# A sandwich of attention and gated FFN on one core: Gelu split into value and later rounded copy, the last batch in halves, the first loads and all queue orders changed

## Chip, cores and metric

The kernel runs on one core of a Trainium2 chip. Its time is device microseconds of an execution, the median over the runs shown.

## What is computed

For 16 batches of 512 rows with 128 features, all float32 (cut from the reference):

```
x = x + layernorm(attention(layernorm(x)))
x = x + layernorm(ffn(layernorm(x)))
attention(x) = softmax((x * w_lhs) @ (x * w_rhs).T) @ x
ffn(x): h = silu(x @ w1.T * s1) * (x @ w2.T * s2)
        h = gelu(h @ h1.T * sh1);  h = gelu(h @ h2.T * sh2)
        return h @ w3.T * s3
```

The hidden width is 512; the weight matrices are ternary, the column scales s are not.

## The kernel before

A batch is one tile: 128 partitions by 4 row tiles. The hidden layers are kept turned, hidden index on partitions, in four chunks m = 0 to 3 of 128x512. A float32 operand is multiplied as two rounded parts: a high part (`hA_hi`, `hB_hi`, `hC_hi`, `e_hi`) and the rest (`hA_lo` and so on), each against the exact rounded weight, so that each pair (m, k) of a hidden layer is two matmuls of 512 columns.

For one batch the stages are these, with the lines of the profile. TensorE (PE) turns the normalised x (`turn_x`, L284), makes four score banks (`scores`, L279), subtracts the row maxima (`shift`, L306) and multiplies the exponentials with x (`attend`, L319 to L321, 12 matmuls for each of four blocks). ScalarE (ACT) writes the exponential twice, in float32 and rounded (`softmax`, L1271 and L1272), and VectorE (DVE) takes the difference `e_lo` (L1806). Normalisations are DVE statistics and one GpSimd (POOL) power (L2497). The FFN follows on four PSUM banks `hid_bank0` to `hid_bank3`: `gated` (L279), Silu (L1289), product `hA` (L1888), its high part (L1294) and low part (L1894); layer 1 (L348), `gelu1`; layer 2, `gelu2`; layer 3 into `score_bank2`; then `scale_y` (L1314), `turn_y` (L284), normalise (L1821) and add (POOL, L2523). Three activation tables (Exp, Silu, Gelu) are loaded in turn (L1331).

`gelu1` writes the value `hB` (L1301) and at once, from it, the scaled rounded `hB_hi` (L1303); only then does it tell PE that the bank is free and DVE that it may make `hB_lo` (L1899). `gelu2` evaluates the Gelu twice from the bank, as `hC` (L1308) and rounded `hC_hi` (L1309); POOL makes `hC_lo` (L2518).

```
nc.scalar.activation(hB[:, m, :], hid_bank[m][:, :], ACT.Gelu, scale=sh1_scaled[:, m:m + 1]).then_inc(hB_ready[m], 1)
act.wait_ge(hB_ready[m], b + 1)
nc.scalar.mul(hB_hi[:, m, :], hB[:, m, :], b_scale[:, 0:1]).then_inc(gelu1_done[m], 1)
```

Every engine runs a list written out by hand, a call for each stage of each batch, in its `start`, `step(i)` and `finish`; inside a layer the order of its pairs follows tables such as `ORDER1`. Three to four batches are in flight: in `step(i)` PE works on scores of batch i, the gated product and layer 1 of i-2, layer 2 of i-3. An engine runs its list strictly in order, so a wait holds all behind it. All transfers are on SP's queue. At the start PE runs `keep_warm` matmuls of constants (L290) between its first stages.

## Time and profile before

| | |
|---|---|
| median of 3 runs | 492.51 us (492.2 to 493.72) |
| the profiled execution, its own time | 493.23 us |
| its span, first to last instruction | 491.0 us |
| PE busy | 456.8 us (93%) |
| DVE, ACT busy | 417.0 us (85%), 413.6 us (84%) |
| POOL busy | 253.4 us (52%) |
| chain that ended last | PE 34%, ACT 31%, DVE 22%, issue 5%, POOL 4% |

Busy shares are means over a start of some 45 us, a long middle in which all batches overlap, and an end in which the last batch runs alone; they have to be read by stage. A matmul's busy time overlaps the next one's: of 512 columns it shows 0.38 us, while its neighbours start 0.216 us apart.

### The profile page before, as it was taken

How to read it: one execution, taken by the hardware profiler on the slowest of the kernel's cores; microseconds unless marked ns; L12 is line 12 of the kernel's file. 1: busy time of each engine (PE TensorE's matmuls, PEld its weight loads, DVE VectorE, ACT ScalarE, POOL GpSimd, SP SyncE). 2: the span in 40 equal slices, each digit the busy share in tenths (PEclk: the TensorE clock that was granted, in tenths of full speed). 3: DMA queues.
4: the chain of work that ended last, by engine and by line, in shares of the span. 5: the costliest groups of instructions: out<-in, count | busy, mean ns of one | idle time of the engine just before them, and what ended most of it. 6: DMA issues, size and time to landing. Idle time of an engine off the chain costs nothing.

```text
span 491.0 us, 8141 instructions
## 1 busy us (share of the span) xinstructions
PE 456.8 (93%) x2619; PEld 258.0 (53%) x2619; DVE 417.0 (85%) x1228; ACT 413.6 (84%) x715; POOL 253.4 (52%) x269
## 2 busy tenths in 40 slices
...
DMA packets 22554, 16.01 MB, mean 33 GB/s; under 512 B 17648, under 2 KB 17648, under 8 KB 22512
## 3 DMA queue, kind: packets, MB, share of 16 engines
...
q8 instruction: 23, 0.38, 0.3%
q14 instruction: 19, 0.16, 0.1%
...
## 4 chain that ended last, share of the span: by engine, by line
PE 34%; ACT 31%; DVE 22%; issue 5%; POOL 4%; DMA 2%; POOLq 0%; SPq 0%; ACTq 0%; DVEq 0%
PE hid_bank L348 16%; PE hid_bank L279 7%; ACT hB_hi L1303 6%; ACT hB L1301 5%; ACT e_hi L1272 5%; PE score_bank L279 5%; ACT exps L1271 4%; ACT L1331 4%; PE score_bank L348 4%; DVE hB_lo L1899 3%; DVE row_max L1849 3%; DVE hA L1888 3%; ACT hC L1308 2%; DVE x2n L1821 2%; ACT hC_hi L1309 2%
## 5 line engine op out<-in xcount | busy, mean ns | idle before, releaser
L348 PE MATMUL hid_bank<-hB_hi,h_hi 128*128 128x512 f16 x256 | 97.3, 380 | 8.6 <-DVE hB_lo L1899 6.9
L2518 POOL TENSOR_TENSOR hC_lo<-hC,hC_hi 128x512 fp32r<-128x512 f32 x64 | 81.3, 1289 | 40.9 <-ACT hC_hi L1309 40.8
L348 PE MATMUL hid_bank<-hA_hi,h_hi 128*128 128x512 f16 x256 | 97.5, 381 | 1.7 <-DVE hA L1888 1.6
L348 PE MATMUL hid_bank<-hA_lo,h_hi 128*128 128x512 f16 x256 | 97.0, 379 | 0.0
L348 PE MATMUL hid_bank<-hB_lo,h_hi 128*128 128x512 f16 x256 | 97.0, 379 | 0.0
L2483 POOL TENSOR_SCALAR ln_x_var_eps<-ln_x_mean_var 128x4 f32<-128x4 f32 x32 | 11.4, 358 | 119.9 <-DVE ln_x_mean_var L1816 118.8
L1899 DVE SCALAR_TENSOR_TENSOR hB_lo<-hB,b_scale,hB_hi 128x512 f16<-128x512 f32 x64 | 52.3, 823 | 18.3 <-ACT hB_hi L1303 18.2
L279 PE MATMUL hid_bank<-x2T,g_hi 128*128 128x512 f16 x256 | 63.9, 381 | 2.5 <-DVE hA L1888 1.2
L1308 ACT ACTIVATE hC<-hid_bank,sh_scaled 128x512 f32<-128x512 f32 x64 | 44.4, 694 | 20.4 <-PE hid_bank L348 20.2
L1331 ACT ACT_TABLE_LOAD x44 | 56.5, 1283 | 1.5 <-PEq L2726 0.7
L1888 DVE SCALAR_TENSOR_TENSOR hA<-hid_bank,s_scaled,gate 128x512 f32<-128x512 f32 x64 | 46.6, 746 | 8.2 <-ACT gate L1289 7.5
L1271 ACT ACTIVATE exps<-score_bank 128x512 f32<-128x512 f32 x64 | 39.5, 617 | 16.5 <-PE score_bank L306 16.3
L348 PEld LDWEIGHTS hid_bank<-hB_hi,h_hi 128*128 128x128 bf16 x256 | 24.9, 97 | 49.3 <-DVE hB_lo L1899 19.1
L319 PE MATMUL score_bank<-xn_hi,e_hi 128*128 128x129 f16 x256 | 47.2, 225 | 1.1 <-ACT e_hi L1272 0.9
L1303 ACT ACTIVATE hB_hi<-hB,b_scale 128x512 f16<-128x512 f32 x64 | 46.2, 722 | 2.1
L1289 ACT ACTIVATE gate<-hid_bank,columns 128x512 f32<-128x512 f32 x64 | 42.4, 682 | 6.4 <-PE hid_bank L279 6.4
L321 PE MATMUL score_bank<-xn_hi,e_lo 128*128 128x129 f16 x256 | 47.2, 225 | 0.0
L320 PE MATMUL score_bank<-xn_lo,e_hi 128*128 128x128 f16 x256 | 47.2, 224 | 0.0
L1294 ACT CAST hA_hi<-hA 128x512 f16<-128x512 f32 x64 | 39.1, 614 | 9.2 <-DVE hA L1888 9.1
L1849 DVE TENSOR_REDUCE row_max<-score_bank 128x1 f32<-128x512 f32 x64 | 42.7, 682 | 3.9 <-PE score_bank L279 3.8
L1894 DVE TENSOR_TENSOR hA_lo<-hA,hA_hi 128x512 f16<-128x512 f32 x64 | 44.4, 702 | 0.5 <-ACT hA_hi L1294 0.3
L1309 ACT ACTIVATE hC_hi<-hid_bank,sh_scaled 128x512 fp32r<-128x512 f32 x64 | 44.4, 694 | 0.0
...
## 6 DMA issues: line engine op xcount, KB each, us to landing
x_in<-x_dram SPq DMA_DIRECT2D x16, 256.0 KB, 2.8
out_dram<-y_out SPq DMA_DIRECT2D x16, 256.0 KB, 2.0
...
w_raw<-weights_dram SPq DMA_DIRECT2D x1, 256.0 KB, 4.0
x2T<-x_split SPq DMA_TRANSPOSE x16, 3.1
columns<-columns_dram SPq DMA_DIRECT2D x1, 9.5 KB, 5.6
```

Source lines behind the costliest of these rows:

```text
L279: mm = nc.tensor.matmul(out, lhs, rhs, start=(n == 0), stop=(n == len(pairs) - 1))
L319: nc.tensor.matmul(mix(t), hi, x_hi, start=(j == BLOCKS[b][0] and t % 2 == 0), stop=False, skip_group_check=True)
L348: mm = nc.tensor.matmul(bank[:, :], lhs, rhs, start=(k == order[0] and n == 0), stop=(k == order[-1] and n == len(pairs) - 1))
L1271: nc.scalar.activation(exps[:, j, :], score_bank[j][:, :], ACT.Exp)
L1303: nc.scalar.mul(hB_hi[:, m, :], hB[:, m, :], b_scale[:, 0:1]).then_inc(gelu1_done[m], 1)
L1308: nc.scalar.activation(hC[:, m, :], hid_bank[m][:, :], ACT.Gelu, scale=scale)
L1309: nc.scalar.activation(hC_hi[:, m, :], hid_bank[m][:, :], ACT.Gelu, scale=scale).then_inc(gelu2_done[m], 1)
L1331: nc.scalar.activation(table_loader[:, column:column + 1], ones[:, 0:1], function)
L1849: nc.vector.tensor_reduce(row_max[:, j:j + 1], score_bank[j][:, :], AX.X, ALU.max).then_inc(max_ready[j], 1)
L1888: nc.vector.scalar_tensor_tensor(hA[:, m, :], hid_bank[2 * (m % 2) + 1][:, :], s2_scaled[:, m:m + 1], gate[:, m, :], ALU.mult, ALU.mult).t ...
L1899: nc.vector.scalar_tensor_tensor(hB_lo[:, m, :], hB[:, m, :], b_scale[:, 0:1], hB_hi[:, m, :], ALU.mult, ALU.subtract).then_inc(hB_lo_read ...
L2518: nc.gpsimd.tensor_tensor(hC_lo[:, m, :], hC[:, m, :], hC_hi[:, m, :].bitcast(f32), ALU.subtract).then_inc(hC_lo_ready[m], 1)
```

## The change

`gelu1` becomes two calls, the Gelu (which now frees the bank) and `high_B`; `gelu2` becomes the Gelu and `high_C`, which rounds `hC` from SBUF instead of evaluating a second time. The two can stand apart in ACT's list. For the last batch, layer 2, Gelu, layer 3 and everything after run in two halves of 256 columns, on half banks; there DVE instead of POOL takes `hC_lo` and adds the residual, and the store is two transfers. SP loads x of batch 0 and the columns before any weight. All five lists and the order tables are written in a new order.

```diff
 def gelu1(b, m):
-    nc.scalar.activation(hB[:, m, :], hid_bank[m][:, :], ACT.Gelu, scale=sh1_scaled[:, m:m + 1]).then_inc(hB_ready[m], 1)
-    act.wait_ge(hB_ready[m], b + 1)
-    nc.scalar.mul(hB_hi[:, m, :], hB[:, m, :], b_scale[:, 0:1]).then_inc(gelu1_done[m], 1)
+    nc.scalar.activation(hB[:, m, :], hid_bank[m][:, :], ACT.Gelu, scale=sh1_scaled[:, m:m + 1]).then_inc(gelu1_done[m], 1)
+def high_B(b, m):
+    act.wait_ge(gelu1_done[m], b + 1)
+    nc.scalar.mul(hB_hi[:, m, :], hB[:, m, :], b_scale[:, 0:1]).then_inc(hB_hi_ready[m], 1)
 def gelu2(b, m):
-    nc.scalar.activation(hC[:, m, :], hid_bank[m][:, :], ACT.Gelu, scale=scale)
-    nc.scalar.activation(hC_hi[:, m, :], hid_bank[m][:, :], ACT.Gelu, scale=scale).then_inc(gelu2_done[m], 1)
+    nc.scalar.activation(hC[:, m, :], hid_bank[m][:, :], ACT.Gelu, scale=sh2_scaled[:, m:m + 1]).then_inc(gelu2_done[m], 1)
+def high_C(b, m):
+    act.wait_ge(gelu2_done[m], b + 1)
+    nc.scalar.copy(hC_hi[:, m, :], hC[:, m, :]).then_inc(hC_hi_ready[m], 1)
+def gelu2_part(m, h):
+    act.wait_ge(h2_mm[2 * h + m // 2], LAST + 1)
+    nc.scalar.activation(hC[:, m, cols], half_bank(m, h), ACT.Gelu, scale=scale)
+    nc.scalar.activation(hC_hi[:, m, cols], half_bank(m, h), ACT.Gelu, scale=scale).then_inc(gelu2_done[m], 1)
...
+def half_bank(m, h):
+    return hid_bank[2 * h + m // 2][:, m % 2 * HALF:(m % 2 + 1) * HALF]
+def low_C_part(m, h):      # DVE
+    dve.wait_ge(gelu2_done[m], LAST + h + 1)
+    minus(hC_lo[:, m, cols], hC[:, m, cols], hC_hi[:, m, cols].bitcast(f32)).then_inc(hC_lo_ready[m], 1)
...
 # SP
+load_x(0)
+load_columns()
 load_weights(2)
-load_x(0)
+load_weights(0)
 load_weights(5)
-load_weights(0)
-load_columns()
...
 # PE, last batch
+layer3_part(general, 2, 1)
+turn_y_part(0)
+layer3_part(general, 3, 1)
+turn_y_part(1)
...
 # PE, start
 attend(0, 2)
+keep_warm(8)
 gather_low()
...
-keep_warm(10)
+spread_maxima()
 pe.wait_ge(att_n_ready, 1)
 scores(1, 0)
...
 # ACT, last batch
+gelu2_part(0, 0)
+gelu2_part(1, 0)
+gelu2_part(3, 0)
+gelu2_part(2, 0)
+gelu2_part(1, 1)
+gelu2_part(0, 1)
+gelu2_part(2, 1)
+gelu2_part(3, 1)
+scale_y_part(0)
+scale_y_part(1)
```

The three places of the lists that matter here follow. The first is ACT in the middle, batch 6, from its first Gelu on. Before:

```order
L1301 ACTIVATE hB<-hid_bank1,sh1_scaled 128x512
L1303 ACTIVATE hB_hi<-hB,b_scale 128x512
L1301 ACTIVATE hB<-hid_bank0,sh1_scaled 128x512
L1303 ACTIVATE hB_hi<-hB,b_scale 128x512
L1301 ACTIVATE hB<-hid_bank3,sh1_scaled 128x512
L1303 ACTIVATE hB_hi<-hB,b_scale 128x512
L1278 ACTIVATE sum_eps<-score_bank0 128x2
L1278 ACTIVATE sum_eps<-score_bank1 128x2
L1301 ACTIVATE hB<-hid_bank2,sh1_scaled 128x512
L1303 ACTIVATE hB_hi<-hB,b_scale 128x512
```

The same batch after the change:

```order
L1371 ACTIVATE hB<-hid_bank1,sh1_scaled 128x512
L1371 ACTIVATE hB<-hid_bank0,sh1_scaled 128x512
L1375 ACTIVATE hB_hi<-hB,b_scale 128x512 x2
L1371 ACTIVATE hB<-hid_bank3,sh1_scaled 128x512
L1371 ACTIVATE hB<-hid_bank2,sh1_scaled 128x512
L1375 ACTIVATE hB_hi<-hB,b_scale 128x512
L1348 ACTIVATE sum_eps<-score_bank0 128x2
L1348 ACTIVATE sum_eps<-score_bank1 128x2
L1375 ACTIVATE hB_hi<-hB,b_scale 128x512
```

The Gelus stand in pairs ahead of their rounded copies. The second place is DVE in the same stretch of a middle step, from the last `hA_lo` to `x2_split`. Before:

```order
L1894 TENSOR_TENSOR hA_lo<-hA,hA_hi 128x512
L1806 TENSOR_TENSOR e_lo<-exps,e_hi 128x512 x4
L1810 BN_STATS ln_y_stats<-score_bank3 128x6 x4
L1816 BN_AGGR ln_y_mean_var<-ln_y_stats 128x2 x4
L1816 BN_AGGR ln_x1_mean_var<-ln_x1_stats 128x2 x4
L1899 SCALAR_TENSOR_TENSOR hB_lo<-hB,b_scale,hB_hi 128x512 x2
L1821 TENSOR_SCALAR x2n<-x1,ln_x1_mean_var,ln_x1_rstd 128x128 x4
L1899 SCALAR_TENSOR_TENSOR hB_lo<-hB,b_scale,hB_hi 128x512 x2
L1821 TENSOR_SCALAR y_out<-score_bank3,ln_y_mean_var,ln_y_rstd 128x128 x4
L1806 TENSOR_TENSOR x2_split<-x2n,x2_split 128x512
```

After the change:

```order
L2108 TENSOR_TENSOR hA_lo<-hA,hA_hi 128x512
L2030 BN_AGGR ln_x1_mean_var<-ln_x1_stats 128x2 x4
L2024 BN_STATS ln_y_stats<-score_bank3 128x6 x4
L2020 TENSOR_TENSOR e_lo<-exps,e_hi 128x512 x3
L2030 BN_AGGR ln_y_mean_var<-ln_y_stats 128x2 x4
L2020 TENSOR_TENSOR e_lo<-exps,e_hi 128x512
L2035 TENSOR_SCALAR x2n<-x1,ln_x1_mean_var,ln_x1_rstd 128x128 x4
L2113 SCALAR_TENSOR_TENSOR hB_lo<-hB,b_scale,hB_hi 128x512 x4
L2020 TENSOR_TENSOR x2_split<-x2n,x2_split 128x512
L2035 TENSOR_SCALAR y_out<-score_bank3,ln_y_mean_var,ln_y_rstd 128x128 x4
```

The statistics of y moved ahead of `e_lo`, `x2n` ahead of all `hB_lo`. The third place is DVE at the very start. Before:

```order
L1810 BN_STATS ln_x_stats<-x_in 128x6 x4
L1816 BN_AGGR ln_x_mean_var<-ln_x_stats 128x2 x4
L1978 CAST h_hi<-w_raw 128x1024
L1978 CAST g_hi<-w_raw 128x1024
L1821 TENSOR_SCALAR xn<-x_in,ln_x_mean_var,ln_x_rstd 128x128 x4
L1913 TENSOR_TENSOR wlr<-columns 128x1
L1927 TENSOR_REDUCE maxima<-w_raw 128x1
```

After the change:

```order
L2024 BN_STATS ln_x_stats<-x_in 128x6 x4
L2030 BN_AGGR ln_x_mean_var<-ln_x_stats 128x2 x4
L2159 TENSOR_TENSOR wlr<-columns 128x1
L2164 TENSOR_TENSOR s12<-columns 128x4
L2165 TENSOR_REDUCE maxima<-columns 128x1
L2168 TENSOR_REDUCE maxima<-s12 128x1
L2035 TENSOR_SCALAR xn<-x_in,ln_x_mean_var,ln_x_rstd 128x128 x4
L2224 CAST h_hi<-w_raw 128x1024
L2173 TENSOR_REDUCE maxima<-w_raw 128x1
```

The two casts of weights no longer stand ahead of the first normalisation. In PE's list of a middle step, all 16 pairs of layer 1 now stand ahead of the four `attend` blocks (before, four pairs stood between and after them), `attend` begins with the block whose exponentials ACT makes last, and `turn_y` stands after six pairs of layer 1 instead of nine. In ACT's list `high_A` of chunk 2 stands between the load of the Exp table and the first `softmax`; before, it stood ahead of that load; for batch 0 one further Gelu table load stands ahead of the Exp table.

## Rows read from the trace of the kernel before

**Rows 1.** Busy time by stretch: us, then PE, PEld, DVE, ACT, POOL, clock, DMA, GB/s.

```profile
0.00:44.57 44.57, 36.16 (x200) 27.44 (x200) 37.48 (x122) 22.11 (x42) 18.81 (x29) 0.89 0.31 102
240.00:270.00 30.00, 28.87 (x170) 16.26 (x168) 27.22 (x82) 27.43 (x48) 17.30 (x19) 1.00 0.14 41
60.00:470.00 410.00, 395.72 (x2313) 218.49 (x2311) 357.23 (x1035) 371.77 (x641) 218.02 (x223) 1.00 0.10 25
470.00:491.00 21.00, 11.03 (x51) 5.27 (x48) 7.89 (x28) 8.18 (x13) 11.07 (x11) 0.84 0.10 37
```

**Rows 2.** Who waited for whom (us in total, times, longest), and PE's timeline there.

```profile
PE hid_bank L348 <- DVE hB_lo L1899: 6.9, 10, 1.0
...
233.38 0.38 PE L348 MATMUL hid_bank<-hB_lo,h_hi 128*128 128x512 f16 x1
234.79 0.39 PE L348 MATMUL hid_bank<-hB_hi,h_hi 128*128 128x512 f16 x1 [1.03 <-DVE hB_lo L1899]
```

**Rows 3.** ACT's timeline, batch 6: start, us, line, operation, [idle before <- releaser].

```profile
227.83 0.67 ACT L1301 ACTIVATE hB<-hid_bank,sh_scaled 128x512 f32<-128x512 f32 x1
228.53 0.72 ACT L1303 ACTIVATE hB_hi<-hB,b_scale 128x512 f16<-128x512 f32 x1
...
232.64 0.72 ACT L1303 ACTIVATE hB_hi<-hB,b_scale 128x512 f16<-128x512 f32 x1
...
235.44 0.69 ACT L1308 ACTIVATE hC<-hid_bank,sh_scaled 128x512 f32<-128x512 f32 x1 [1.56 <-PE hid_bank L348]
236.02 0.68 ACT L1309 ACTIVATE hC_hi<-hid_bank,sh_scaled 128x512 fp32r<-128x512 f32 x1
```

**Rows 4.** The last two `hB_lo` of that batch on DVE, and POOL's timeline beside them.

```profile
232.32 0.74 DVE L1899 SCALAR_TENSOR_TENSOR hB_lo<-hB,b_scale,hB_hi 128x512 f16<-128x512 f32 x1
233.40 1.33 DVE L1899 SCALAR_TENSOR_TENSOR hB_lo<-hB,b_scale,hB_hi 128x512 f16<-128x512 f32 x1 [0.34 <-ACT hB_hi L1303]
...
232.49 1.70 POOL L2523 TENSOR_TENSOR y_out<-y_out,x 128x512 f32<-128x512 f32 x1
```

**Rows 5.** Groups of ACT by line and shape: count, busy us, mean ns, idle before.

```profile
L1309 ACT ACTIVATE hC_hi<-hid_bank,sh_scaled 128x512 fp32r<-128x512 f32 x64 | 44.4, 694 | 0.0
L1294 ACT CAST hA_hi<-hA 128x512 f16<-128x512 f32 x64 | 39.1, 614 | 9.2 <-DVE hA L1888 9.1
L1278 ACT ACTIVATE sum_eps<-score_bank 128x2 f32<-128x2 f32 x32 | 3.6, 163 | 1.1 <-PE score_bank L321 1.0
```

**Rows 6.** The start: loads (KB, us to landing), then SP, DVE and PE timelines.

```profile
x_in<-x_dram SPq DMA_DIRECT2D x16, 256.0 KB, 2.8
...
0.72 0.39 SPq L212 DMA_DIRECT2D w_raw<-weights_dram  x1
...
5.01 0.87 DVE L1810 BATCH_NORM_STATS2 ln_x_stats<-x_in 128x6 f32<-128x128 f32 x4 [5.01 <-DMA x_in<-x_dram]
8.67 1.11 DVE L1821 TENSOR_SCALAR xn<-x_in,ln_x_mean_var,ln_x_rstd 128x128 f32<-128x128 f32 x4
...
2.30 6.38 PE L290 MATMUL hid_bank<-hC_lo,minus_ones 128*128 128x512 f32 x18 [2.30 <-POOL hC_lo L2543]
9.84 0.66 PE L284 MATMUL score_bank<-ident,xn 128*128 128x128 f32 x4 [1.16 <-DVE xn L1821]
```

**Rows 7.** PE after the first scores of batch 1: timeline, then a stretch as in Rows 1.

```profile
33.83 1.61 PE L306 MATMUL score_bank<-max_diag,minus_ones 128*128 128x512 f32 x3 [2.68 <-DVE max_diag L1853]
...
33.80:44.00 10.20, 9.13 (x52) 7.05 (x53) 10.02 (x33) 8.12 (x14) 4.92 (x5) 0.51 0.15 28
```

**Rows 8.** The end, timelines of ACT and POOL.

```profile
467.07 0.69 ACT L1301 ACTIVATE hB<-hid_bank,sh_scaled 128x512 f32<-128x512 f32 x1 [0.29 <-PE hid_bank L348]
...
475.84 4.96 POOL L2518 TENSOR_TENSOR hC_lo<-hC,hC_hi 128x512 fp32r<-128x512 f32 x4
...
484.79 1.02 POOL L2497 TENSOR_TENSOR ln_y_rstd<-ln_y_var_eps,minus_half 128x4 f32<-128x4 f32 x1
...
487.29 1.26 POOL L2523 TENSOR_TENSOR y_out<-y_out,x 128x512 f32<-128x512 f32 x1 [0.24 <-DVE y_out L1821]
```

More of the change, by code:

```diff
@@ L369, in layer3, with layer2_part, layer3_part, turn_y_part @@
                 layer(w3_bank, k, ORDER3[b], products(general, W3 + k * P, hC[:, k, :], hC_hi[:, k, :], hC_lo[:, k, :]), w3_mm)
+            def layer2_part(general, m, k, h):
+                pe.wait_ge(hB_lo_ready[k], LAST + 1)
+                cols, order = half_columns(h), ORDER2_PART[2 * h + m // 2]
+                pairs = products(general, H2 + k * H + m * P, hB[:, k, cols], hB_hi[:, k, cols], hB_lo[:, k, cols])
+                for n, (lhs, rhs) in enumerate(pairs):
+                    mm = nc.tensor.matmul(half_bank(m, h), lhs, rhs, start=((m, k) == order[0] and n == 0),
+                                          stop=(k == [b for a, b in order if a == m][-1] and n == len(pairs) - 1),
+                                          skip_group_check=True)
+                if (m, k) == order[-1]:
+                    mm.then_inc(h2_mm[2 * h + m // 2], 1)
+            def layer3_part(general, k, h):
+                pe.wait_ge(hC_lo_ready[k], LAST + h + 1)
+                cols, order = half_columns(h), ORDER3_PART[h]
+                pairs = products(general, W3 + k * P, hC[:, k, cols], hC_hi[:, k, cols], hC_lo[:, k, cols])
+                for n, (lhs, rhs) in enumerate(pairs):
+                    mm = nc.tensor.matmul(w3_half_bank[h][:, 0:HALF], lhs, rhs, start=(k == order[0] and n == 0),
+                                          stop=(k == order[-1] and n == len(pairs) - 1))
+                if k == order[-1]:
+                    mm.then_inc(w3_mm, 1)
+            def turn_y_part(h):
+                pe.wait_ge(yT_ready, LAST + h + 1)
+                for t in range(T // 2):
+                    mm = nc.tensor.transpose(y_half_bank[h][:, t * P:(t + 1) * P],
+                                             yT[:, h * HALF + t * P:h * HALF + (t + 1) * P], ident[:, :])
+                mm.then_inc(y_turned, 1)
             def turn_y(b):
@@ L1175, in finish @@
                     gated(general, N - 1, 0)
+                    pe.wait_ge(y_n_ready, N - 3)
+                    turn_y(N - 3)
                     pe.wait_ge(gelu2_done[2], N - 1)
@@ L1238, in main @@
+                    turn_y_part(1)
                 ramp()
-                for i in range(6, 12):
+                for i in range(7, 13):
                     step(i)
@@ L1399, in start @@
                 silu(1, 0)
+                high_C(0, 1)
                 silu(1, 1)
@@ L1708, in start @@
                 silu(12, 1)
+                scale_y(11)
                 high_A(12, 0)
-                scale_y(11)
                 silu(12, 2)
                 high_A(12, 1)
+                high_A(12, 2)
                 silu(12, 3)
                 fetch_exp()
-                high_A(12, 2)
                 high_A(12, 3)
+                softmax(14, 2)
                 softmax(14, 3)
@@ L1772, in start @@
                 gelu1(14, 0)
+                high_B(14, 1)
+                high_B(14, 0)
                 gelu1(14, 2)
+                high_B(14, 2)
                 gelu1(14, 3)
+                high_B(14, 3)
+                scale_y(13)
                 high_x2(15)
                 gelu2(14, 0)
+                high_C(14, 0)
+                gelu2(14, 1)
+                high_C(14, 1)
                 gelu2(14, 3)
-                gelu2(14, 1)
+                high_C(14, 3)
                 gelu2(14, 2)
```

1755 lines of the change are left out of this document (943 added, 812 removed).

## The prediction

> **What bounds it now.** First the table of busy time by stretch. Between 60 and 470 us TensorE is busy 395.7 of 410 us [rows 1]: 14.3 us of idle time is all that the middle can lose, and a typical 30 us hold 28.87 us of PE against 27.2 of DVE and 27.4 of ACT. So the middle is TensorE's, with two engines close behind, and the change takes no matmul away there. Time can come from three places: the start, where DVE is busy 37.5 of 44.6 us and PE waits for it; the idle time of the middle; and the end, where PE is busy only 11 of 21 us.
>
> Second, who waited for whom. The largest wait of PE in the middle is on `hB_lo`, ten times, 6.9 us in total, up to 1.0 us [rows 2]. It recurs at one place: PE has done the pairs of layer 2 whose operands exist and stands until the last chunk's `hB_lo` comes; its starts are 1.41 us apart where 0.216 is the pitch, so 1.19 us are lost. The ACT timeline shows why: Gelu, rounded copy, Gelu, copy, each waiting for the one ahead of it; the first copy starts at 228.53, the last at 232.64, so 1.37 us for each pair, and ACT then idles 1.56 us for PE [rows 3]. The last `hB_lo` takes 1.33 us instead of 0.74, while a POOL addition of 1.70 us runs beside it [rows 4].
>
> **The sum, part by part**, against the profiled execution's 493.2 us (0.7 above the median of 492.5).
>
> *Middle, the split Gelus.* Two Gelus with no wait between start 0.58 us apart [rows 3]; a copy waits 0.70 us for its own Gelu. In the order before, the last copy is done 232.64 + 0.72 - 227.83 = 5.53 us after the first Gelu starts. In the new one the starts are 0, 0.58, 1.16, 1.79, 2.42, 3.0, 3.6 and 4.3, so it is done at 5.0: 0.5 us sooner. On DVE the statistics of y stand ahead of `e_lo`, so POOL's addition comes over 2 us sooner and no longer beside the last `hB_lo`: 0.6 us more. Together 1.1 us, about the wait. Against it, `x2n` now stands ahead of the first `hB_lo` and the first copy is 0.5 us later; the four `attend` blocks, moved behind layer 1, cover that (48 matmuls). I count ten waits, 6.9 us and 0.16 us each that the busy time hides, 8.5 us, and leave 0.2 us at each for a last chunk still late: **6.5 us gained**. Its bounds are 14.3 us, if no idle time is left [rows 1], and nothing, if the waits only change their name.
>
> `gelu2` as Gelu and copy costs about nothing: 0.70 us of waiting and a copy from SBUF, for which the nearest row is `hA_hi`, 614 ns, against a second Gelu of 694 [rows 5]. Its cover is the 1.56 us for which ACT waits there; without it a step would grow by 0.1 us or so. The bank's earlier release alone gains nothing, since PE waits for `hB_lo`, not for the bank. Loads of x of batches 4 and 5 now stand behind the second transpose on SP; a load lands in 2.8 us [rows 6] and DVE wants batch 4 some 5 us after it made that transpose's input, so nothing; uncovered, at most those 2.8 us, once.
>
> *Start.* x lands at 5.01 us behind a weight load that was issued first; first in the queue it should land 2.8 us after the first issue at 0.72, near 3.5. Statistics and power keep their length, and the wait for a weight cast goes, so `xn`, at 8.67 before, could start at 6.5. But PE must first run 16 warming matmuls instead of 18, of 0.35 us each, and is done near 8.0, against its first turn at 9.84 [rows 6]: 1.8 us. From there DVE sets the pace with the same work in another order. Its list up to the last maximum of batch 1 still holds four weight casts, three weight maxima and the statistics of x1, which I add up to shifts of batch 1 at 33.3 against 33.83 [rows 7]; `e_lo` of batch 1 ends 1.4 us sooner. One further table load (1.3 us) falls into ACT's idle time. I take **1.0 us gained** when the gated product of batch 0 starts; bounds 2.5 gained (clock full) and 2.5 lost (below).
>
> *End.* T is the start of the last batch's first Gelu, 467.07. Before, the span ends at T + 23.9: POOL's four `hC_lo` run 475.84 to 480.80, layer 3, `yT` and turns follow, then statistics, power, normalise, an addition of 1.26 us at 487.29, and 2.45 us of store [rows 8]. After: layer 2 has the same columns and begins near T + 3.5, so its four groups end near T + 6.6, 8.1, 9.6 and 10.7. A Gelu of 256 columns is not in the trace. 614 ns at 512 and 163 at 2 columns [rows 5] give 0.88 ns a column, so 694 - 225 = 0.47 us, 0.35 apart; sixteen of them end near T + 12.6. A DVE `hC_lo` of half size (0.4 us, half of an `hB_lo` [rows 4]), `yT`, half the turns, statistics and two powers of 1.02 us in sequence on POOL lead to additions done at T + 18.0, and with the store's 2.45 us to T + 20.3: **3.6 us gained**. Bounds: 4.5 if a power of half the columns is shorter; 2.0 if a half Gelu costs as much as a whole one in pitch (0.58), 3.7 us more on ACT, less the 2 us in which ACT would wait for groups anyway.
>
> The Trainium skill (ScalarE: Activation LUTs, What ACT_TABLE_LOAD costs) puts a fixed 186 ns on an activation, 93 ns more for a scale in memory and 0.833 ns a column, which speaks against halves: 493 ns, 400 apart, would end the Gelus 0.6 us later and make the total 0.6 us longer. No row before has a 256-column activation.
>
> Sum: 493.2 - 1.0 - 6.5 - 3.6 = 482.1 us for an execution like the profiled one, 481.4 beside the median; I say **481.5 us**.
>
> **Rivals.**
> 1. *The wait changes place.* `attend` now begins with the block whose exponentials ACT makes last, and no layer 1 is left beside it; PE then waits there for `e_lo` instead. For it: ACT and DVE work over 27 of 30 us [rows 1], so steps some 3% shorter leave them little. Against: ACT also works 0.5 us less before the last `hB_hi`. Start and end remain: 492.5 - 4.6 = 487.9 us.
> 2. *The middle packs fully.* 12 of the 14.3 idle us go, with 2 at the start and 4.3 at the end: 474 us. For it: PE is busy 96% of these stretches already [rows 1]. Against: every step has many hand-overs between three nearly full engines.
> 3. *The clock at the start.* Before, PE stands 2.68 us ahead of the shifts of batch 1, and the next 10 us run at a granted clock of 0.51, the lower of 1.2 and 2.4 GHz [rows 7]. The change takes ten warming matmuls away just there and leaves PE idle for 3.6 us by my count. If the clock falls sooner and rises 5 us later, work of 5 us at full clock takes 10, of which DVE's pace hides half: the start loses 2.5 us instead of gaining 1, 485.0 us. For this the Trainium skill (TensorE: Matmul & The Clock Gate, HAM oscillation) says that an idle TensorE falls back to the lower clock and must earn the higher one by sustained work; the row agrees with the fall. Against: three warming matmuls are added behind the next turn.
> 4. *Slower: `turn_y` blocks PE.* It waits for the first `softmax`, and stands seven matmuls, 1.5 us, behind that block's shift; the two exponentials need about 1.2 us, if they run as the Gelus do. With `high_A` now between table load and `softmax`, ACT may come late: from 0.3 us of lateness on, PE and all behind it stand for the excess in every step. At 1.3 us late, 1 us in each of 13 steps, the 11.1 us and 1.5 more are gone: 494 us. Against: that `high_A` only moved across the load, its work is the same.
> 5. *The split does nothing:* ACT does the same work, the lists merely differ, halves cost what they save: 492.5 us.
>
> **Chances.** Forecast 0.62 (its own range 477 to 486), rival 1 0.18, rival 2 0.08, rival 3 0.06, rival 4 0.04, rival 5 0.02. A measurement tells about 0.3%, 1.5 us, from no change. Forecast, rivals 2 and 3 and nearly all of rival 1 are faster: 0.90; rival 5 and the top of rival 1: 0.05 the same; rival 4 and a bad tail of the forecast: 0.05 slower. The range 476 to 488 leaves out most of rival 2, the upper half of rival 1, rivals 4 and 5.
>
> **What would show it.** Right: PE's wait on `hB_lo` falls from 6.9 us to about 2; the idle time of PE between 60 and 470 us falls from 14 to about 8; the steps of the middle some 0.6 us shorter each; `xn` near 6.5 and the first turn near 8 us; the span's end near 20.3 us after the last batch's first Gelu. Wrong: a new PE wait on `e_lo`, on `turn_y` or on `max_diag` of the size of the old one; a longer stretch at clock 0.5; halves of Gelu near 0.58 us apart.

## The result, and the profile after

The changed kernel takes **479.65 us** (median of 4 runs, 479.42 to 480.81) against 492.76 us (492.2 to 493.72) for the kernel before: ratio 0.9734, 95% interval 0.9713 to 0.9755. That is 13.1 us, faster; 481.5 was predicted, with 476 to 488 as the range. The profiled execution took 480.81 us, its span is 478.4 us (491.0 before, so 12.6 us less).

The first view is the busy time by stretch of the changed kernel, with the columns of [rows 1].

```profile
0.00:42.80 42.80, 34.62 (x200) 26.81 (x201) 36.35 (x120) 21.87 (x42) 20.91 (x29) 0.92 0.29 100
60.00:457.00 397.00, 390.42 (x2274) 215.58 (x2272) 355.16 (x1028) 360.41 (x632) 212.01 (x219) 1.00 0.12 28
240.00:270.00 30.00, 29.95 (x175) 16.80 (x173) 27.99 (x82) 27.69 (x49) 16.94 (x19) 1.00 0.17 45
457.00:478.40 21.40, 14.89 (x109) 11.12 (x107) 13.77 (x43) 12.66 (x28) 7.50 (x10) 0.92 0.11 38
```

PE now idles 6.6 us in the middle, where it idled 14.3 [rows 1], and a typical 30 us hold 29.95 us of PE. The gated product of batch 0 starts at 42.8 us (44.57 before), the last batch's first Gelu at 457.59 (467.07 before), and the span ends 20.8 us later (23.9 before). So the 12.6 us of these two executions are **1.8 at the start, 7.7 in the middle, 3.1 at the end**; 1.0, 6.5 and 3.6 were predicted. The idle time of the middle fell by those 7.7 us.

The wait of [rows 2] in the changed kernel:

```profile
PE hid_bank L367 <- DVE hB_lo L2113: 1.9, 3, 0.8
```

The wait on `hB_lo` fell from ten times 6.9 us in all to three times 1.9 us. Why shows in the timelines of ACT, DVE and POOL in batch 6, which answer to [rows 3, 4]:

```profile
224.04 1.25 ACT L1371 ACTIVATE hB<-hid_bank,sh_scaled 128x512 f32<-128x512 f32 x2
225.18 1.33 ACT L1375 ACTIVATE hB_hi<-hB,b_scale 128x512 f16<-128x512 f32 x2
226.41 1.26 ACT L1371 ACTIVATE hB<-hid_bank,sh_scaled 128x512 f32<-128x512 f32 x2
227.55 0.73 ACT L1375 ACTIVATE hB_hi<-hB,b_scale 128x512 f16<-128x512 f32 x1
228.26 0.74 ACT L1375 ACTIVATE hB_hi<-hB,b_scale 128x512 f16<-128x512 f32 x1
...
230.49 0.69 ACT L1379 ACTIVATE hC<-hid_bank,sh_scaled 128x512 f32<-128x512 f32 x1 [0.98 <-PE hid_bank L367]
...
224.81 1.10 DVE L2035 TENSOR_SCALAR x2n<-x,ln_x_mean_var,ln_x_rstd 128x128 f32<-128x128 f32 x4
225.93 3.86 DVE L2113 SCALAR_TENSOR_TENSOR hB_lo<-hB,b_scale,hB_hi 128x512 f16<-128x512 f32 x4
...
225.99 1.82 POOL L2752 TENSOR_TENSOR y_out<-y_out,x 128x512 f32<-128x512 f32 x1
```

The last copy is done 4.96 us after the first Gelu starts (5.53 before), the last `hB_lo` 5.75 us after it (6.90 before). DVE makes all four in one go, behind `x2n`. POOL's addition starts 1.95 us after the first Gelu (4.65 before), beside the first two of them, of which the second takes 1.76 us; the last one is free of it and takes 0.75 us (1.33 before). The six steps between the Gelu table loads of batches 4 and 10 take 27.0 to 27.2 us each, one of them 27.83; before they took 28.0 to 28.4.

The start, as in [rows 6, 7], timelines of DVE and PE; the third line is the warming matmuls:

```profile
3.39 0.87 DVE L2024 BATCH_NORM_STATS2 ln_x_stats<-x_in 128x6 f32<-128x128 f32 x4 [3.39 <-DMA x_in<-x_dram]
6.11 1.11 DVE L2035 TENSOR_SCALAR xn<-x_in,ln_x_mean_var,ln_x_rstd 128x128 f32<-128x128 f32 x4 [1.12 <-POOL ln_x_rstd L2717]
2.30 6.22 PE L309 MATMUL hid_bank<-hC_lo,minus_ones 128*128 128x512 f32 x16 [2.30 <-POOL hC_lo L2772]
8.36 0.60 PE L303 MATMUL score_bank<-ident,xn 128*128 128x128 f32 x4
...
33.69 1.31 PE L325 MATMUL score_bank<-max_diag,minus_ones 128*128 128x512 f32 x4 [3.51 <-DVE max_diag L2067]
```

A stretch behind these shifts, in the columns of [rows 1]:

```profile
33.70:44.00 10.30, 9.47 (x67) 7.50 (x68) 9.80 (x36) 7.42 (x16) 2.51 (x4) 0.67 0.14 28
```

`xn` starts 2.6 us sooner, but the shifts of batch 1 only 0.14 us sooner; the rest of the 1.8 us is gained behind them, where the granted clock is 0.67 instead of 0.51. The row of the shifts names `max_diag`, but the last `max_diag` is done at 33.34 us. What ends last is PE's own branch on `low_total`, the sum that tells whether a weight has low bits. The loading of that sum and the branch, by line (how often, then shortest, median and longest in ns, then the start in us):

```profile
L1318 PEldq TENSOR_LOAD <-low_total x1: 483/483/483, 29.8 to 29.8; - x1
L1319 PEldq COMPARE_BRANCH  x1: 3327/3327/3327, 30.3 to 30.3; - x1
```

The branch ends at 33.63 us, the first shift starts 0.06 us later. It could begin no sooner, since the new list of DVE makes `low_total` at 29.57 us, where the old one made it at 25.56; before, the loading stood behind the scores of batch 1, and the branch ended at 33.78.

The end, as in [rows 8], timelines of ACT, POOL and DVE:

```profile
457.59 0.68 ACT L1371 ACTIVATE hB<-hid_bank,sh_scaled 128x512 f32<-128x512 f32 x1
...
464.93 0.47 ACT L1393 ACTIVATE hC<-hid_bank,sh_scaled 128x256 f32<-128x256 f32 x1 [1.91 <-PE hid_bank L395]
465.30 0.47 ACT L1394 ACTIVATE hC_hi<-hid_bank,sh_scaled 128x256 fp32r<-128x256 f32 x1
...
470.28 0.58 ACT L1394 ACTIVATE hC_hi<-hid_bank,sh_scaled 128x256 fp32r<-128x256 f32 x1
...
472.97 0.71 POOL L2726 TENSOR_TENSOR ln_y_rstd<-ln_y_var_eps,minus_half 128x2 f32<-128x2 f32 x1
...
475.76 0.42 DVE L2155 TENSOR_TENSOR y_out<-y_out,x 128x256 f32<-128x256 f32 x1
```

The half Gelus follow each other after 0.36 us, the last one ends 13.3 us after the first Gelu of the batch; POOL's powers of half size take 0.71 us, not 1.02.

### The profile page after: what moved, and what is told of

Read it like the earlier page. It is cut to its first block, busy times and chain, and to the rows that moved or that the text cites. A ratio compares the mean times of both kernels' runs of the same rounds, so it can differ in the third digit from the quotient of the medians.

```text
span 478.4 us, 8244 instructions
## 1 busy us (share of the span) xinstructions
PE 456.1 (95%) x2660; PEld 261.7 (55%) x2660; DVE 420.9 (88%) x1238; ACT 409.4 (86%) x725; POOL 247.9 (52%) x266
## 4 chain that ended last, share of the span: by engine, by line
PE 70%; DVE 16%; ACT 8%; POOL 2%; issue 2%; POOLq 0%; ACTq 0%
PE hid_bank L367 37%; PE hid_bank L298 8%; PE score_bank L298 6%; PE score_bank L367 4%; PE score_bank L325 3%; DVE row_max L2063 3%; DVE hA L2102 2%; PE score_bank L303 2%; PE score_bank L338 2%; PE score_bank L340 2%; PE score_bank L339 2%; DVE hB_lo L2113 2%; PE hid_bank L309 2%; ACT hC L1379 1%; DVE hA_lo L2108 1%
## 5 line engine op out<-in xcount | busy, mean ns | idle before, releaser
L2747 POOL TENSOR_TENSOR hC_lo<-hC,hC_hi 128x512 fp32r<-128x512 f32 x60 | 75.4, 1277 | 44.0 <-ACT hC_hi L1383 43.9
L367 PE MATMUL hid_bank<-hB_hi,h_hi 128*128 128x512 f16 x240 | 91.1, 380 | 2.0 <-DVE hB_lo L2113 1.9
L367 PE MATMUL hid_bank<-hB_lo,h_hi 128*128 128x512 f16 x240 | 90.9, 379 | 0.0
L298 PE MATMUL hid_bank<-x2T,g_hi 128*128 128x512 f16 x256 | 65.0, 381 | 1.4 <-DVE hA L2102 1.2
L1379 ACT ACTIVATE hC<-hid_bank,sh_scaled 128x512 f32<-128x512 f32 x60 | 41.0, 689 | 17.1 <-PE hid_bank L367 17.0
L367 PEld LDWEIGHTS hid_bank<-hA_hi,h_hi 128*128 128x128 bf16 x256 | 24.9, 97 | 39.4 <-issue 7.8
L2020 DVE TENSOR_TENSOR e_lo<-exps,e_hi 128x512 f16<-128x512 f32 x64 | 41.8, 686 | 4.0 <-ACT e_hi L1342 4.0
L1375 ACT ACTIVATE hB_hi<-hB,b_scale 128x512 f16<-128x512 f32 x64 | 43.7, 721 | 0.4
L367 PEld LDWEIGHTS hid_bank<-hB_hi,h_hi 128*128 128x128 bf16 x240 | 23.4, 98 | 33.9 <-DVE hB_lo L2113 9.0
L2732 POOL CAST xn_hi<-xn 128x512 f16<-128x512 f32 x16 | 15.9, 997 | 48.9 <-DVE xn L2035 48.9
```

The source lines that it names most:

```text
L298: mm = nc.tensor.matmul(out, lhs, rhs, start=(n == 0), stop=(n == len(pairs) - 1))
L367: mm = nc.tensor.matmul(bank[:, :], lhs, rhs, start=(k == order[0] and n == 0), stop=(k == order[-1] and n == len(pairs) - 1))
L1379: nc.scalar.activation(hC[:, m, :], hid_bank[m][:, :], ACT.Gelu, scale=sh2_scaled[:, m:m + 1]).then_inc(gelu2_done[m], 1)
L2747: nc.gpsimd.tensor_tensor(hC_lo[:, m, :], hC[:, m, :], hC_hi[:, m, :].bitcast(f32), ALU.subtract).then_inc(hC_lo_ready[m], 1)
```

## The experiments

All ratios are to the kernel before, with 95% intervals; the changed kernel's is 0.9734. The step is read from the Gelu table loads of batches 4 to 10 in each trace, six of them.

| run | median, us | ratio | step, us |
|---|---|---|---|
| kernel before | 492.76 | 1 | 28.0 to 28.4 |
| changed kernel | 479.65 | 0.9734 (0.9713 to 0.9755) | 27.0 to 27.2, once 27.83 |
| a_pairs_undone | 487.02 | 0.9887 (0.987 to 0.9903) | 27.6 |
| a_ystats_back | 479.61 | 0.9733 (0.9717 to 0.975) | 27.2 |
| b_pairs | 498.39 | 1.0096 (1.0067 to 1.0125) | 28.1 to 28.6 |
| b_pairs_dve | 499.49 | 1.0132 (1.0113 to 1.0151) | 28.3 to 29.1 |
| a_x2n_back | 484.75 | 0.9836 (0.9807 to 0.9864) | 28.1 five times, once 27.0 |
| a_attend_back | 495.02 | 1.0051 (1.0036 to 1.0067) | 29.4 to 30.2 |
| b_all3 | 494.58 | 1.0029 (1.0015 to 1.0044) | 27.2 to 27.7, once 28.3 |
| a_whole_pool | 482.59 | 0.9797 (0.9767 to 0.9827) | 27.0 to 27.2 |
| a_weight_first | 481.75 | 0.9762 (0.9741 to 0.9784) | 27.1 to 27.2, three times 27.8 to 27.9 |
| a_warm_shift1 | 483.72 | 0.9826 (0.9803 to 0.985) | 27.0 to 27.2 |
| a_gelu2_twice | 486.04 | 0.9858 (0.9837 to 0.9879) | 27.0 to 27.2, once 27.83 |
| c_best | 480.61 | 0.9745 (0.9721 to 0.9769) | 27.8 four times, 27.1 twice |

**The pairs, taken away.** In ACT's list every copy of layer 1 stands directly behind its Gelu again, in all batches (the first two of batch 6 shown):

```diff
 gelu1(6, 1)
+high_B(6, 1)
 gelu1(6, 0)
-high_B(6, 1)
 high_B(6, 0)
```

> The changed kernel, with every rounded copy of layer 1's Gelu put back directly behind its own Gelu on ScalarE; the bank is still freed by the Gelu, all other lists stay. Theory (the pairing is half of the middle's gain): the last rounded copy is done 0.5 us later in each of some 13 steps, TensorE's wait on hB_lo comes back from 1.9 us to 4 or more, and the kernel is 2 to 5 us slower than the changed one (482 to 485 us). Rival (TensorE's own new order, with attend behind layer 1, carries the middle): under 0.7 us slower, the wait on hB_lo stays near 1.9.

It is 7.4 us slower than the changed kernel at the medians. PE's wait on `hB_lo` is back:

```profile
PE hid_bank L367 <- DVE hB_lo L2113: 6.4, 11, 1.1
```

A step is 0.5 us longer, as much as the copy is late: in the new order the pairing is worth its full 0.5 us. The profiled executions differ by 5.5 us of span. The six steps of the table make 2.2 of them (one of the six was long in the changed kernel's trace), the batches ahead of these steps 0.9, those behind them 2.4. From the last Gelu table load on both take 22.8 us.

**The statistics of y, back behind `e_lo`.**

```diff
-y_statistics(i - 4)
 low_e(i - 1, 3)
 low_e(i - 1, 1)
 low_e(i - 1, 2)
-aggregate(ln_y, i - 4)
 low_e(i - 1, 0)
+y_statistics(i - 4)
+aggregate(ln_y, i - 4)
```

> The changed kernel, with the statistics of y behind the four e_lo again in the six looped steps of VectorE, as they stood before. Theory (POOL's addition beside the last hB_lo costs 0.6 us a step): the addition comes some 2 us later and again lies beside the last hB_lo; 0.3 to 0.6 us in each of six steps, 1.8 to 3.6 us slower than the changed kernel. Rival (the addition lengthens whichever hB_lo runs beside it, and a slot is left for that): under 0.7 us slower, only another hB_lo is long.

No difference at the medians: 479.61 us. But the run does not bring back what it was meant to bring back. DVE and POOL in batch 6, whose Gelus start at 222.10 us:

```profile
226.37 1.55 DVE L2113 SCALAR_TENSOR_TENSOR hB_lo<-hB,b_scale,hB_hi 128x512 f16<-128x512 f32 x2 [0.79 <-ACT hB_hi L1375]
...
224.60 2.10 POOL L2752 TENSOR_TENSOR y_out<-y_out,x 128x512 f32<-128x512 f32 x1
```

The addition starts 2.50 us after the first Gelu, 0.55 us later than in the changed kernel and still 2.15 us sooner than before. It is over when the last `hB_lo` begins, which takes 0.74 us. So the place of y's statistics is worth little; what the addition would cost beside the last `hB_lo` of the changed kernel this run does not test. In the kernel before POOL first makes the power of x1, for which DVE aggregates last, and a rounded `xn`; the aggregation of x1 stays early in this run. No run moves it alone.

**The pairs alone, and with DVE's order, in the kernel before.** `gelu1` is split there as in the change; the copies then follow two Gelus, and in the second run DVE's looped list has `y_statistics`, `aggregate(ln_x1)` and `normalize_x1` where the change put them.

```diff
 gelu1(6, 1)
 gelu1(6, 0)
+high_B(6, 1)
+high_B(6, 0)
```

> The kernel before with one edit: on ScalarE the Gelus of layer 1 in pairs ahead of their rounded copies (Gelu, Gelu, copy, copy), the bank freed by the Gelu. Theory (the pairing is half of the middle's gain): the last copy is done 0.4 to 0.5 us sooner in each step, TensorE's wait on hB_lo falls from 6.9 us to about 3, and the kernel is 3 to 5 us faster than before (488 to 489.5 us). Rival (pairing alone only moves the wait, since in the old order the first copy, which the first pairs of layer 2 need, comes 0.5 us later with nothing to cover it): no faster than 1 us, or slower.

> The kernel before with the pairs and, in the five looped steps of VectorE, the statistics of y and the aggregation of x1 ahead of e_lo and x2n ahead of all hB_lo, as in the changed kernel. Theory: on top of the pairs 0.4 to 0.6 us in each of five steps, since POOL's addition leaves the last hB_lo: 5 to 8 us faster than before (485 to 487.5 us). Rival (TensorE's order carries the middle): under 1.5 us faster than before, and TensorE then waits for y to be turned or for e_lo instead.

Both are slower than before, by 5.6 and 6.7 us at the medians. Most of that lies outside the six steps, where the pairs were made by rule: in the traces 2.0 and 2.2 us ahead of them and 2.8 us behind them. The six steps lose 0.8 and 2.3 us; none of them gains. Of the first run, PE's largest wait:

```profile
PE hid_bank L348 <- DVE hB_lo L1965: 12.2, 23, 1.0
```

and the timelines of DVE and POOL beside the Gelus that start at 230.18:

```profile
232.07 1.76 DVE L1965 SCALAR_TENSOR_TENSOR hB_lo<-hB,b_scale,hB_hi 128x512 f16<-128x512 f32 x2 [0.89 <-ACT hB_hi L1305]
233.76 1.10 DVE L1887 TENSOR_SCALAR x2n<-x,ln_x_mean_var,ln_x_rstd 128x128 f32<-128x128 f32 x4
234.78 2.42 DVE L1965 SCALAR_TENSOR_TENSOR hB_lo<-hB,b_scale,hB_hi 128x512 f16<-128x512 f32 x2
...
234.95 1.70 POOL L2589 TENSOR_TENSOR y_out<-y_out,x 128x512 f32<-128x512 f32 x1
```

ACT's last copy is early, done 5.0 us after the first Gelu, but DVE makes `x2n` between the second and third `hB_lo` and starts the last one at 5.27 us; there the addition lies beside it, and it takes 1.75 us, 1.0 more than alone. So it still ends 7.0 us after the first Gelu (6.90 before): the wait has only moved to DVE and POOL. With DVE's new order as well, PE waits 6.1 us, ten times, for `e_lo` in `attend`, and layer 1's last pairs, which stand behind `attend` there, hold the fourth Gelu for 1.06 us. What the pairs lose outside the six steps was not taken apart.

**Each of the two others, taken away from the changed kernel.**

```diff
 # DVE
-normalize_x1(i - 3)
 low_B(i - 4, 1)
 low_B(i - 4, 0)
+normalize_x1(i - 3)
 low_B(i - 4, 3)
 # PE, the other run
-layer1(general, i - 3, 1, 3)
-layer1(general, i - 3, 3, 3)
-layer1(general, i - 3, 3, 1)
-layer1(general, i - 3, 3, 2)
 attend(i - 1, 2)
 attend(i - 1, 3)
+layer1(general, i - 3, 1, 3)
 attend(i - 1, 1)
 attend(i - 1, 0)
+layer1(general, i - 3, 3, 3)
+layer1(general, i - 3, 3, 1)
+layer1(general, i - 3, 3, 2)
```

> The changed kernel, with the normalisation x2n (1.03 us on VectorE) back between the second and the third hB_lo in the six looped steps, as it stood before. Theory now (the run of pairs alone had its last copy early but its last hB_lo late, because VectorE does x2n in between): the last hB_lo ends 0.5 to 1 us later in each of six steps and TensorE's wait on hB_lo returns, 2.5 to 5 us slower than the changed kernel (482 to 485 us). Rival (VectorE has slack there, only the last copy counts): under 0.8 us slower.

> The changed kernel, with TensorE's four attend blocks again among the last pairs of layer 1 in the six looped steps (two blocks, one pair, two blocks, three pairs), as they stood before. Theory now (attend behind all of layer 1 gives e_lo 0.9 us more time and lets the last Gelu start without waiting for TensorE): TensorE waits for e_lo 0.3 to 0.7 us in each of six steps and the last Gelu comes later, 2 to 5 us slower than the changed kernel. Rival (the place of attend is worth nothing, pairs and VectorE's order carry the middle): under 0.7 us slower, no wait on e_lo.

`x2n` in its old place costs 5.1 us, 0.9 us a step; DVE's timeline, Gelus from 224.77 on:

```profile
226.66 2.43 DVE L2113 SCALAR_TENSOR_TENSOR hB_lo<-hB,b_scale,hB_hi 128x512 f16<-128x512 f32 x2 [1.05 <-ACT hB_hi L1375]
229.01 1.11 DVE L2035 TENSOR_SCALAR x2n<-x,ln_x_mean_var,ln_x_rstd 128x128 f32<-128x128 f32 x4
230.04 1.41 DVE L2113 SCALAR_TENSOR_TENSOR hB_lo<-hB,b_scale,hB_hi 128x512 f16<-128x512 f32 x2
```

DVE idles 1.05 us ahead of the first `hB_lo`, the time in which `x2n` now runs, and the last one ends 6.7 us after the first Gelu. `attend` in its old place costs 15.4 us; PE and ACT there:

```profile
227.88 0.22 PE L338 MATMUL score_bank<-xn_hi,e_hi 128*128 128x129 f16 x1 [1.49 <-DVE e_lo L2020]
...
229.87 1.26 ACT L1371 ACTIVATE hB<-hid_bank,sh_scaled 128x512 f32<-128x512 f32 x2 [2.02 <-PE hid_bank L367]
```

PE stands 1.49 us for `e_lo`, and the pair (1, 3) behind it finishes the chunk with which ACT begins, so ACT stands 2.02 us as well. The size was expected at 2 to 5 us; the edit put the first Gelu's chunk behind the wait, which the kernel before did not. So this run shows that these lists cannot take `attend` in that place, not what its move alone is worth.

**All three, in the kernel before.**

```diff
 # beyond the two edits above: PE
+layer1(general, i - 2, 3, 3)
+layer1(general, i - 2, 2, 2)
+layer1(general, i - 2, 2, 0)
+layer1(general, i - 2, 2, 3)
 attend(i, 1)
 attend(i, 0)
-layer1(general, i - 2, 3, 3)
 attend(i, 3)
 attend(i, 2)
-layer1(general, i - 2, 2, 2)
-layer1(general, i - 2, 2, 0)
-layer1(general, i - 2, 2, 3)
```

> The kernel before with three edits: the pairs on ScalarE in all batches, VectorE's new order in its five looped steps, and TensorE's attend blocks behind all sixteen pairs of layer 1 in its six looped steps. Pairs alone and pairs with VectorE's order were slower than before (498.4 and 499.5). Theory now (the three only work together): a looped step falls from 28.0 us, and from 28.4 with two of the edits, to 27.2 to 27.5 us; with the two other edits' loss outside the loop still there, 6 to 8 us faster than the kernel with two edits (491 to 493.5 us). Rival (what the tables and the rest of the lists changed carries the middle): the looped step stays at 28.0 or more, 496 us or more.

The step falls from 28.4 to mostly 27.2 to 27.7 us, below the 28.0 of the kernel before, which neither of the smaller sets did. The six steps together take 3.1 us less than before; the changed kernel's take 5.3 less, and what its other orders add was not taken apart. The total gains 4.9 us over two edits, 1 us less than expected, and is still slower than the kernel before, by the same losses ahead of and behind the six steps (2.8 us each).

**The end.** The last batch is whole again, in the order of the kernel before:

```diff
-layer2_part(general, 2, 1, 0)
...
+layer2(general, N - 1, 1, 3)
...
-low_C_part(0, 0)
...
+low_C_last(3)
```

> The changed kernel, with the last batch whole from layer 2 on, as before: whole Gelus, hC_lo and the last addition on POOL, one store. Theory (the end term of the sum): 2.6 to 4 us slower than the changed kernel (482.3 to 483.7 us), the span ending near T + 23.9, T the start of the last batch's first Gelu. Rival (halves pay twice the fixed costs and only overlap what ended early anyway): under 1.5 us slower.

2.9 us slower at the medians; from the last Gelu table load to the span's end it takes 26.1 us instead of 22.8. The term stands, at the lower edge of what was expected.

**The start.**

```diff
+load_weights(2)
 load_x(0)
 load_columns()
-load_weights(2)
 load_weights(0)
```

> The changed kernel, with one weight load (512 KB) again issued ahead of x of batch 0 on SP's queue; columns and the rest stay as changed. Theory (the start term of the sum): x lands 1.3 to 1.7 us later, near 5.0 us, xn and the first turn of TensorE come 1.2 to 1.5 us later, VectorE's chain with them, and 0.6 to 1.5 us of it reach the end (480.3 to 481.2 us). Rival (VectorE's 2.4 us of waits between 5 and 10 us take it up, the gain of the start came from the other lists): under 0.4 us slower, with the shifts of batch 1 at 33.7 us as now.

x lands at 5.24 us and `xn` starts at 7.97, 1.9 us later than in the changed kernel; the gated product of batch 0 starts at 43.42 instead of 42.8 and the first Gelu table load at 58.26 instead of 57.50, both executions at a granted clock of 0.66 between 34 and 44 us. So x first is worth some 0.7 us against this execution; but seven executions of the changed start load that table at 56.19 to 57.50 us, and against the earliest it is 2.1. The medians differ by the ratios by 1.4 us, but executions also differ in how many steps take 27.8 us (below), which is no matter of the loads.

```diff
 def ramp():
+    keep_warm(10)
     shift(1, 3)
```

> The changed kernel, with ten warming matmuls put into TensorE's 3.5 us of idle time ahead of the shifts of batch 1, about where the change took ten away. Theory (the clock costs little, VectorE sets the pace there): the granted clock between 33.7 and 41.4 us rises from about half to nearly full, the attend blocks of batch 1 take 2 us less, and 0.3 to 1.0 us of it reach the end: 478.7 to 479.4 us. Rival (the clock at the start costs what the third rival of the prediction says, 2.5 us or more): 477.2 us or less. A second rival (VectorE hides it all): within 0.3 us of the changed kernel.

Slower, 4.5 us by the ratios, 1.5 us at the first Gelu table load of the profiled execution. That execution took 481.28 us and was the shortest of five, the others took 483.66 to 485.81, so the trace does not show all of the loss. PE's timeline:

```profile
28.76 0.40 PE L298 MATMUL score_bank<-xT_hi,aT_lo 128*128 128x512 f32 x1
32.80 3.95 PE L309 MATMUL hid_bank<-hC_lo,minus_ones 128*128 128x512 f32 x10 [3.65 <-issue]
36.59 1.09 PE L325 MATMUL score_bank<-max_diag,minus_ones 128*128 128x512 f32 x4
```

Between the scores and the shifts of batch 1 stands the branch on `low_total`, and PE issues nothing for 3.65 us there. The warming matmuls came behind it, 0.39 us apart, and pushed the shifts to 36.59 us, though the last `max_diag` was done at 32.32. So this run does not decide what the clock costs.

**The second Gelu.**

```diff
-nc.scalar.activation(hC[:, m, :], hid_bank[m][:, :], ACT.Gelu, scale=sh2_scaled[:, m:m + 1]).then_inc(gelu2_done[m], 1)
+nc.scalar.activation(hC[:, m, :], hid_bank[m][:, :], ACT.Gelu, scale=sh2_scaled[:, m:m + 1])
+nc.scalar.activation(hC_hi[:, m, :], hid_bank[m][:, :], ACT.Gelu, scale=sh2_scaled[:, m:m + 1]).then_inc(gelu2_done[m], 1)
```

`high_C` then does nothing, and POOL waits for the Gelu.

> The changed kernel, with the rounded hC_hi of all whole batches again evaluated as a second Gelu from the bank, which is freed only after it. Theory (that half of the split is worth nothing: two Gelus take 1.16 us, Gelu, wait and copy 1.24 us in the changed trace, and TensorE waits for other things): within 0.7 us of the changed kernel. Rival (the bank that comes free 0.5 us sooner feeds the gated product): 1.5 us or more slower, with a wait of TensorE on the second Gelu.

The theory holds in the six steps alone, which take the same time; for the kernel the rival is right. It is 6.1 us slower by the ratios, all of it in the batches ahead of and behind these steps: from the first Gelu table load to the second 28.44 us instead of 26.88, from the last but one to the last 20.96 instead of 19.95. A wait of PE's gated product (L298) for the second Gelu is there, which the changed kernel does not have:

```profile
PE hid_bank L298 <- ACT hC_hi L1380: 2.2, 3, 0.8
```

It comes at 127, 404 and 431 us, outside the six steps: there the bank's earlier release does feed PE. PE's waits for `hA` grow too, from 2.7 us to 5.5, as the Silus come later. ACT near the end, first in the changed kernel:

```profile
447.83 0.69 ACT L1379 ACTIVATE hC<-hid_bank,sh_scaled 128x512 f32<-128x512 f32 x1
448.54 1.28 ACT L1416 ACT_TABLE_LOAD   x1
...
449.94 1.25 ACT L1359 ACTIVATE gate<-hid_bank,columns 128x512 f32<-128x512 f32 x2
451.08 0.62 ACT L1383 CAST hC_hi<-hC 128x512 fp32r<-128x512 f32 x1
```

and with the second Gelu:

```profile
452.16 0.69 ACT L1379 ACTIVATE hC<-hid_bank,sh_scaled 128x512 f32<-128x512 f32 x1
452.75 0.68 ACT L1380 ACTIVATE hC_hi<-hid_bank,sh_scaled 128x512 fp32r<-128x512 f32 x1
453.45 1.28 ACT L1416 ACT_TABLE_LOAD   x1
...
454.85 1.25 ACT L1359 ACTIVATE gate<-hid_bank,columns 128x512 f32<-128x512 f32 x2
```

A copy from SBUF needs no Gelu table, so it can wait behind the Silu table load and two Silus; a second Gelu cannot. In the changed kernel the Silus start 2.11 us after the start of the last Gelu, here 2.69. Whether other lists, written for that order, would take part of it back was not tried.

**A version that might beat both.** Three casts of weights from DVE to ACT, the total of low bits and one power sooner; at the end, two half copies from ACT to DVE.

```diff
 # ACT
 middle_gated()
+round_weights(4)
+round_weights(1)
+round_weights(3)
 # DVE, last half
+high_C_part(2, 1)
+high_C_part(3, 1)
 low_C_part(2, 1)
 low_C_part(3, 1)
```

> The changed kernel with two further edits. Start: the three casts of weights that VectorE makes between 26 and 34 us go to ScalarE, which idles 7.9 us there; VectorE takes the total of the low bits 3 us sooner, and POOL makes the power of batch 2 ahead of the first residual addition. End: of the second half, the rounded hC_hi of the chunks 2 and 3 is copied by VectorE instead of a second Gelu on ScalarE. Theory (VectorE sets the pace of the start): the shifts of batch 1 start at 32.4 to 32.9 us instead of 33.7, the first Gelu table of batch 0 is loaded at 54.7 to 55.7 us where seven runs of the same start had 56.2 to 57.5, and the end is 0.4 us shorter: 1.2 to 2.2 us faster than the changed kernel, 0.969 to 0.971 of the kernel before. Rival (TensorE's branch, 3.65 us in the run with warming matmuls, or the low clock holds the start instead): shifts of batch 1 no sooner than 33.4 us, the table at 56 us or later, and within 0.6 us of the changed kernel.

It is no faster than the changed kernel, as far as the intervals tell. The start came as expected in its first half: shifts at 32.22 us. The run does not tell its theory from its rival, since with the total of the low bits the branch begins sooner too: it ends at 32.10 us, the last `max_diag` at 32.16. The first Gelu table load came at 56.06 us, later than expected and just ahead of the seven executions' 56.19 to 57.50, with a granted clock of 0.71 between 34 and 44 us. The end became 0.3 us longer, so the copies on DVE gain nothing. And four of its six steps took 27.8 us, three more than in the changed kernel's trace, which gave back 2.0 us. The lists of the loop are the same, line for line; DVE and POOL in such a step:

```profile
252.95 1.87 DVE L2124 SCALAR_TENSOR_TENSOR hB_lo<-hB,b_scale,hB_hi 128x512 f16<-128x512 f32 x1
...
253.01 1.26 POOL L2769 TENSOR_TENSOR y_out<-y_out,x 128x512 f32<-128x512 f32 x1
```

and in a step of 27.2 us of the changed kernel:

```profile
253.09 0.75 DVE L2113 SCALAR_TENSOR_TENSOR hB_lo<-hB,b_scale,hB_hi 128x512 f16<-128x512 f32 x1
...
253.15 1.82 POOL L2752 TENSOR_TENSOR y_out<-y_out,x 128x512 f32<-128x512 f32 x1
```

Both begin within 0.06 us of each other. In one the addition has its usual 1.26 us and the first `hB_lo` waits for it, 1.87 us; in the other `hB_lo` has its 0.75 us and the addition waits. PE wants that first `hB_lo`: in this long step its row shows a wait of 0.84 us, in the short step none. All nine long steps in the traces of this order have the first pair of durations. The Trainium skill (SBUF — State Buffer, SBUF: two separate sides) says that VectorE, with two operands from SBUF, and GpSimd, when it reads SBUF, lock a shared port for a whole instruction, and that whichever starts first keeps it. The rows agree that one waits for the other. Which starts first they do not tell: `hB_lo` begins 0.06 us ahead in both, and in one of them it waits.

## Why the prediction was right or wrong

**Middle, 6.5 us predicted, 7.7 measured: the right place and both halves of the right size, with one cause misnamed and one condition booked as a cost.** The last copy is done 4.96 us after the first Gelu (5.0 predicted, 5.53 before), and taking the pairs away costs 0.5 us a step. The last `hB_lo` takes 0.75 us instead of 1.33, so "0.6 us more" came as well, and it ends 1.15 us sooner in all (1.1 predicted). The reason given, "the statistics of y stand ahead of `e_lo`", is not what brings it: with them back the addition moves by 0.55 us of the 2.70 and stays clear of the last `hB_lo`. By the traces the aggregation of x1, which POOL's power of x1 waits for, has the larger part; that is argued, not shown by a run of its own.

What the prediction booked on the other side, "Against it, `x2n` now stands ahead of the first `hB_lo`", is a condition of the gain. `x2n` fills time in which DVE waited for the first copy; in its old place the last `hB_lo` ends 0.9 us later (6.7 us after the first Gelu), and 0.2 of the 1.15 is left. And "the four `attend` blocks, moved behind layer 1, cover that" named as a cover what is a condition as well: without it PE stands for `e_lo` and the Gelus behind PE, though that run also moved the first Gelu's chunk.

The sum treated the three moves as separate terms. Pairs alone, and pairs with DVE's order, gained in none of the six steps of the kernel before; with `attend` behind layer 1 the step fell below 28.0. As the traces read, each edit alone only moves the bound to the next engine of one ring: ACT's copies, DVE's `hB_lo` with POOL's addition beside it, PE's `attend` and layer 2.

"`gelu2` as Gelu and copy costs about nothing" holds in the six steps, where that working was done. "The bank's earlier release alone gains nothing" holds there too, and fails in the batches around them, where PE waits 2.2 us for the second Gelu when the bank is kept for it. The prediction also missed that the copy can be put off behind a table load. Together they make 6.1 us in these lists; no run parts the two.

**Start, 1.0 us predicted, 1.8 in the profiled executions, more on average.** x landing (3.5 predicted, 3.39), `xn` (6.5, 6.11), first turn (8.0, 8.36) and the shifts of batch 1 (33.3, 33.69) came much as worked out. "From there DVE sets the pace" is the step that does not hold up to the shifts: the branch ends 0.30 us behind the last `max_diag` in this trace, and 0.3 to 0.8 us behind it in the six others of this start.

The mis-sized part lies behind the shifts. Four executions of the old start begin the gated product of batch 0 at 43.7 to 44.8 us, seven of the changed start at 41.3 to 42.8, on average 2.5 us sooner; the profiled one is the latest of the seven. The seven are spread from the first turn on: 16 warming matmuls take 5.34 to 6.51 us and end after `xn` is there, so that first turn starts at 7.48 to 8.65 us. In the earliest of them:

```profile
2.30 5.34 PE L309 MATMUL hid_bank<-hC_lo,minus_ones 128*128 128x512 f32 x16 [2.30 <-POOL hC_lo L2772]
```

These 1.2 us of spread are most of the 1.3 at the first Gelu table load, 56.2 to 57.5 us. The granted clock between 34 and 44 us, 0.66 to 0.90, adds less: from the first scores of batch 1 to that load the execution at 0.66 takes 31.1 us, the six at 0.83 to 0.90 take 30.5 to 30.7.

**End, 3.6 us predicted, 3.1 in the trace, 2.9 by undoing it.** Half Gelus 0.36 us apart (0.35 from the rows; the Trainium skill's figures, ScalarE: Activation LUTs, What ACT_TABLE_LOAD costs, gave 0.40, and the trace sides with the rows). Powers of 0.71 us, the better bound. The term that failed is "begins near T + 3.5": PE ends layer 1 at 461.2 us and turns y of batch 14 first, so layer 2 begins at T + 4.1, the last half Gelu ends at T + 13.3 (12.6), the additions at T + 18.6 (18.0). The prediction's own terms, 18.0 and 2.45 us of store, make T + 20.45 and not the 20.3 of its sum; the span ends at T + 20.8.

**The rivals.** 1: no new wait of PE on `e_lo` stands among the waits of the changed kernel; it appears at once when `attend` is moved back, so the rival had the order's effect the wrong way round. 2: 6.6 us of idle time are left, not 2.3; nearly full, but not packed. 3: the clock did not fall longer without the ten matmuls: from 34 to 44 us it is 0.66 to 0.90 in seven executions, 0.50 to 0.66 in four of the old start; the 3.51 us of idle time (3.6 predicted) are there. 4: in the middle no wait of PE for `yT` or the exponentials appears among its waits. 5: the change is 13.1 us faster.
